# DLRM tower with a two-layer interaction network: unrolled VectorE and ScalarE programs, a first tile in plain fp32, and a third split K-tile in layer 1

**Profiler page.** The page is one execution under the profiler, slowest core; times in us unless marked ns, Lnnn a source line. Parts: engine busy times, 40 slices in busy tenths (PEclk is TensorE's granted clock), DMA queues, the critical chain, the costliest instruction groups (busy, mean ns, idle before and its releaser), DMA issues.

```text
span 938.2 us, 18854 instructions
## 1 busy us (share of the span) xinstructions
PE 893.8 (95%) x3664; PEld 669.4 (71%) x3664; DVE 801.4 (85%) x2452; ACT 700.6 (75%) x2289; POOL 733.2 (78%) x408
## 2 busy tenths in 40 slices
PE   4699999999999999999999999999999999999998
PEld 2376777776768777676877767677776767777674
DVE  6689987988989798898979889897988989798992
ACT  2377887787878778787878878787887878788773
POOL 6758888877988888897988889888777777767771
PEclk9899999999999999999999999999999999999999
DMA  8022221111222211122221112222111121211100
GB/s 312 13 57 57 57 57 51 34 43 42 57 57 56 54 34 45 40 56 57 56 56 34 44 39 56 57 56 56 32 42 34 53 55 53 54 34 42 32 1 0
DMA packets 34088, 48.40 MB, mean 52 GB/s; under 512 B 11201, under 2 KB 13809, under 8 KB 33874
## 3 DMA queue, kind: packets, MB, share of 16 engines
q1 hardware_dynamic: 30322, 45.76, 17.2%
q0 software_dynamic: 3680, 1.89, 1.2%
HBM read 9.00 MB, written 0.00 MB: 10 GB/s over the span
## 4 chain that ended last, share of the span: by engine, by line
PE 85%; DVE 9%; issue 5%; DMA 1%; DVEq 1%; ACT 0%; SPq 0%
PE bank L932 24%; PE bank L934 22%; PE bank L933 22%; PE acc L917 6%; DVE small_rows L747 4%; PE acc L908 2%; PE acc L909 2%; PE acc L911 2%; PE x_bank L862 1%; DVE small_rows L741 1%; PE acc L902 1%; PE bank L995 1%; DMA k_of_sb<-in_k_of 1%; PE bank L833 1%; DVE rolled L612 1%
## 5 line engine op out<-in xcount | busy, mean ns | idle before, releaser
L404 POOL TENSOR_TENSOR acc_p<-acc_p,terms 128x1024 f32<-128x1024 f32 x223 | 535.9, 2403 | 146.5 <-ACT terms L541 143.0
L541 ACT ACTIVATE terms<-bank,scale 128x128 f32<-128x128 f32 x1792 | 508.6, 390 | 131.4 <-PE bank L934 124.7
L747 DVE SCALAR_TENSOR_TENSOR small_rows<-bank,scale,small_rows 128x128 f32<-128x128 f32 x1920 | 535.8, 343 | 65.1 <-PE bank L934 63.8
L932 PE MATMUL bank<-w_hi,cur_hi 128*128 128x512 f32 x1024 | 436.3, 426 | 20.7 <-DVE small_rows L747 19.3
L934 PE MATMUL bank<-w_hi,cur_lo 128*128 128x512 f32 x1024 | 404.9, 395 | 0.0
L933 PE MATMUL bank<-w_lo,cur_hi 128*128 128x512 f32 x1024 | 404.8, 395 | 0.0
L932 PEld LDWEIGHTS bank<-w_hi,cur_hi 128*128 128x128 f32 x1024 | 192.4, 188 | 100.7 <-DVE small_rows L747 49.0
L933 PEld LDWEIGHTS bank<-w_lo,cur_hi 128*128 128x128 f32 x1024 | 192.7, 188 | 55.3 <-issue 14.8
L934 PEld LDWEIGHTS bank<-w_hi,cur_lo 128*128 128x128 f32 x1024 | 192.4, 188 | 46.2
L541 ACT ACTIVATE acc_p<-bank,scale 128x128 f32<-128x128 f32 x256 | 72.8, 371 | 10.1 <-PE bank L934 10.1
L683 DVE TENSOR_TENSOR acc<-rolled,x_bank 96x512 f32<-96x512 f32 (+1 forms) x62 | 42.5, 686 | 39.1 <-issue 37.2
(11 more groups left out here) (94 smaller groups left out, 486.5 us busy)
## 6 DMA issues: line engine op xcount, KB each, us to landing
rolled<-x_rep SPq DMA_DIRECT2D x496, 64.0 KB, 2.1
rolled<-x_rep SPq DMA_DIRECT2D x31, 192.0 KB, 2.6
w<-in_w SPq DMA_DIRECT2D x1, 2048.0 KB, 12.8
w_top_sb<-in_w_top SPq DMA_DIRECT2D x2, 512.0 KB
next_rows<-in_tbl,next_ids POOLq DMA_INDIRECT x64, 2.4
small_ids<-in_small_ids SPq DMA_DIRECT2D x1, 832.0 KB, 4.9
rows<-in_tbl,ids_sb POOLq DMA_INDIRECT x51, 2.7
small_rows<-in_small_rows SPq DMA_DIRECT2D x1, 704.0 KB, 9.2
```

The lines of the kernel that those rows point to most:

```text
L404: nc.gpsimd.tensor_tensor(acc4_p[:, par], acc4_p[:, par], terms[:, place], ALU.add).then_inc(s_added_p, 1)
L541: last = nc.scalar.activation(dest[:, c, hh], bank[:, N2 * hh:N2 * (hh + 1)], ACT.Copy, scale=scale[:, par, h, d:d + 1])
L747: nc.vector.scalar_tensor_tensor(out=total, in0=src, scalar=x_h, in1=total, op0=ALU.mult, op1=ALU.add).then_inc(s_added_v, 1)
L932: nc.tensor.matmul(bank[:], hi, w2_hi[:, g], start=True, stop=False)
```

**Timings so far.**

| | before |
|---|---|
| median of 3 runs | 940.49 us (939.66 to 941.11) |
| the profiled execution's own time | 940.06 us |
| its span | 938.2 us |
| TensorE (PE) busy | 893.8 us, 95% |
| VectorE (DVE) busy | 801.4 us, 85% |
| ScalarE (ACT) busy | 700.6 us, 75% |
| GpSimd (POOL) busy | 733.2 us, 78% |
| mean granted TensorE clock | 0.996 of full speed |

**Computes.**

```python
    def _cin_forward(inputs, filters):          # inputs: (512, 32, 32)
        x0 = inputs
        prev = inputs
        outs = []
        for W in filters:                       # (1, 32*32, 128), (1, 32*128, 128)
            z = jnp.einsum('bhd,bmd->bhmd', x0, prev)
            b, h, m, d = z.shape
            z = z.reshape(b, h * m, d)
            cur = jnp.einsum('bpd,pn->bnd', z, W[0])
            cur = jax.nn.relu(cur)
            prev = cur
            outs.append(cur)
        result = jnp.concatenate(outs, axis=1)
        return jnp.sum(result, axis=-1)
...
    e = jnp.stack([tbl_f[ids[:, f]] for f in range(32)], axis=1)   # (512, 32, 32)
    z = _L0_rec_ref(e, L0_rec_filter_0, L0_rec_filter_1)
    h = jnp.concatenate([z.reshape(z.shape[0], -1), dense_ctx], axis=1)
    h = jnp.maximum(h @ W_top1 + b_top1, 0.0)   # 272 -> 512
    h = jnp.maximum(h @ W_top2 + b_top2, 0.0)   # 512 -> 256
    y = h @ W_top3
    return y
```

**Modification.** The pair loops of VectorE and ScalarE become Python loops, so that both programs are straight lines; TensorE, GpSimd and SyncE keep theirs. The first tile's five K-tiles are multiplied in plain fp32 into `z1_first` and with `w1` as it is; its order is 4, 2, 0, 1, 3, and the rounding of the first layer's weights and of the dense operands moves into the first tiles. From the second tile on, K-tile j = 1 is split too: its product stands in a bank of the mixing rotation, in a use of its own at step 7, from which ScalarE rounds it and VectorE takes the rest. The steps of the layer-1 work are laid anew, and the rotation is six banks over 66 uses.

```diff
@@ -58,7 +58,8 @@
 EARLY = 13
 LATE_TILES = 5
 GATHER_TILES = 8
-WARM = 6
+WARM = 4
+FIRST_ORDER = [4, 2, 0, 1, 3]
 SMALL_ROWS = 10 * P
 CHUNKS = 3
 K1T = 3
@@ -68,24 +69,28 @@
 STAGE = 5
 X_T = 12
 X_REP = 13
-PRODUCT = [20, 23, 19, 24, 16]
+PRODUCT = [17, 21, 19, 25, 16]
 FEW_HI = 17
 FEW_LO = 18
-WHOLE = 2
-Z1_HI = {2: 20, 3: 25}
-Z1_LO = {2: 22, 3: 26}
-LAYER1 = [24, 25, 26, 28, 28]
-CUR1_HI = 28
-CUR1_LO = 29
-SUM1 = 30
+WHOLE = 1
+Z1_HI = {1: 22, 2: 20, 3: 26}
+Z1_LO = {1: 23, 2: 22, 3: 27}
+LAYER1 = [24, 26, 26, 29, 29]
+CUR1_HI = 29
+CUR1_LO = 30
+SUM1 = 31
 SCALE = 31
 SUM2 = 12
-USES = [(p, s, way) for p in range(2) for s in range(STEPS) for way in range(WAYS)]
-ROUNDS = [6, 6, 6, 5, 6, 6, 6, 5, 6, 6, 6]
-BANK_OF = [bank for banks in ROUNDS for bank in range(banks)]
+Z_AT = 7
+USES = []
+for p in range(2):
+    for s in range(STEPS):
+        USES += [(p, s, "z")] * (s == Z_AT) + [(p, s, way) for way in range(WAYS)]
+BANKS = 6
+BANK_OF = [n % BANKS for n in range(len(USES))]
 TERMS = 4
...
         terms = sb("terms", [P, TERMS, ED, HG, N2])
+        z1_first = terms[:, 0:J * COLS // (ED * HG * N2) + 1].rearrange(
+            "p t c k n -> p (t c k n)")[:, 0:J * COLS].rearrange("p (j c) -> p j c", j=J)
         acc4_p = sb("acc4_p", [P, 2, ED, HG, N2])
...
-        banks = [ps(f"bank{i}") for i in range(max(ROUNDS))]
+        banks = [ps(f"bank{i}") for i in range(BANKS)]
         acc1 = ps("acc1")
         x_bank = ps("x_bank")
-        by_age = [x_bank] + [banks[k] for k in BANK_OF[-max(ROUNDS):]]
+        by_age = [x_bank] + [banks[k] for k in BANK_OF[-BANKS:]]
         banks_h1, banks_h2, bank_y = by_age[0:4], by_age[4:6], by_age[6]
...
         def whole_z1(tile, j):
-            if j == 2:
-                return acc1[:]
-            return (x_bank if due(tile) else first_x_bank)[:]
+            if j == 1:
+                return bank_of((tile - 1) % 2, Z_AT, "z")[:]
+            return acc1[:] if j == 2 else x_bank[:]
...
             return masked[:, start:start + small[n] * D].rearrange("b (k d) -> b k d", d=D)
-        def over_pairs(eng, pair_of_tiles):
-            pair_of_tiles(-1)
-            pair_of_tiles(0)
-            with eng.Fori(1, LAST) as pair:
+        def over_pairs(pair_of_tiles):
+            for pair in range(-1, LAST + 1):
                 pair_of_tiles(pair)
-            pair_of_tiles(LAST)
         def layer1_work(pair, p, s, at):
@@ -311,6 +316,26 @@
                 part = part.rearrange("p o c -> p (o c)")
             return eng.scalar_tensor_tensor(out=part, in0=src, scalar=0.0, in1=part,
                                             op0=ALU.max, op1=ALU.add)
+        def bank_free(eng, tile, p, s, way):
+            n = USES.index((p, s, way))
+            for back in range(1, 2 * len(USES)):
+                p_was, s_was, way_was = USES[(n - back) % len(USES)]
+                was = tile - p + p_was - 2 * -((n - back) // len(USES))
+                if isinstance(was, int) and was < -2:
+                    return
+                is_used = live(was + 1) and live(was) if way_was == "z" else live(was)
+                if is_used and BANK_OF[(n - back) % len(USES)] == BANK_OF[n]:
+                    break
+            else:
+                return
+            if way_was == "z":
+                eng.wait_ge(s_z1_lo[1], was + 1)
+            elif way_was == 0:
+                eng.wait_ge(s_added_v, UNITS * was + HG * (s_was + 1))
+            else:
+                eng.wait_ge(s_terms, STEPS * was + s_was + 1)
...
                     s_rolled[J - 1], 16)
-                for j in (2, 0, 1, 3):
+                for j in (0, 2, 1, 3):
                     if again:
...
@@ -465,12 +490,22 @@
             for g in range(0, G, 2):
                 nc.scalar.activation(w2_hi[:, g:g + 2], w2[:, g:g + 2], ACT.Copy).then_inc(
                     s_w2_hi, 1)
-            act.wait_ge(s_w1, 1)
-            nc.scalar.activation(w_few[:], w1[0:FEW, J - 1], ACT.Copy).then_inc(s_w_few_hi, 1)
-            nc.scalar.activation(w1_hi[:], w1[:, WHOLE:J - 1], ACT.Copy).then_inc(s_w1_hi, 1)
-            act.wait_ge(s_dense_in, DENSE_IN)
-            nc.scalar.activation(dense_f[:], dense[:], ACT.Copy).then_inc(s_dense_hi, 1)
-            nc.scalar.activation(w_dense_f[:], w_dense[:], ACT.Copy).then_inc(s_dense_hi, 1)
+            def round_w1():
+                act.wait_ge(s_w1, 1)
+                nc.scalar.activation(w_few[:], w1[0:FEW, J - 1], ACT.Copy).then_inc(s_w_few_hi, 1)
+                nc.scalar.activation(w1_hi[:], w1[:, WHOLE:J - 1], ACT.Copy).then_inc(s_w1_hi, 1)
+            def round_dense():
+                act.wait_ge(s_dense_in, DENSE_IN)
+                nc.scalar.activation(dense_f[:], dense[:], ACT.Copy).then_inc(s_dense_hi, 1)
+            def round_w_dense():
+                act.wait_ge(s_dense_in, DENSE_IN)
+                nc.scalar.activation(w_dense_f[:], w_dense[:], ACT.Copy).then_inc(s_dense_hi, 1)
             def stage(tile, pair, p):
...
@@ -503,15 +538,13 @@
             def few_hi(tile):
                 act.wait_ge(s_z_few, tile + 1)
-                if due(tile):
-                    act.wait_ge(s_l1, J * tile)
+                act.wait_ge(s_l1, J * tile)
                 nc.scalar.activation(few[:], acc1[0:FEW], ACT.Copy).then_inc(s_few_hi, 1)
             def round_z1(tile, j):
                 act.wait_ge(s_z1[j], tile + 1)
-                if due(tile):
-                    act.wait_ge(s_l1, J * (tile - 1) + j + 1)
+                act.wait_ge(s_l1, J * tile)
                 nc.scalar.activation(z1_hi[:, j - WHOLE], whole_z1(tile, j), ACT.Copy).then_inc(
                     s_z1_hi[j], 1)
...
                             copy_x(tile, par)
                         for tile, _, _ in layer1_work(pair, p, s, FEW_HI):
-                            few_hi(tile)
+                            if due(tile):
+                                few_hi(tile)
                         for j in Z1_HI:
                             for tile, _, _ in layer1_work(pair, p, s, Z1_HI[j]):
-                                round_z1(tile, j)
+                                if due(tile):
+                                    round_z1(tile, j)
                         for tile, _, par in layer1_work(pair, p, s, CUR1_HI):
                             relu_hi(tile, par)
...
                                             s_dense_f, 1)
-            dve.wait_ge(s_w_few_hi, 1)
-            nc.vector.tensor_tensor(w_few[2 * F:], w1[2 * F:FEW, J - 1],
-                                    w_few[2 * F:].bitcast(F32), ALU.subtract).then_inc(
-                                        s_w_few, 1)
-            dve.wait_ge(s_w1_hi, 1)
-            nc.vector.tensor_tensor(w1_lo[:], w1[:, WHOLE:J - 1], w1_hi[:].bitcast(F32),
-                                    ALU.subtract).then_inc(s_w1_lo, 1)
-            for n in range(G // 2 - 1):
-                rest_of_w2(n)
+            def rests_of_w1():
+                dve.wait_ge(s_w_few_hi, 1)
+                nc.vector.tensor_tensor(w_few[2 * F:], w1[2 * F:FEW, J - 1],
+                                        w_few[2 * F:].bitcast(F32), ALU.subtract).then_inc(
+                                            s_w_few, 1)
+                dve.wait_ge(s_w1_hi, 1)
+                nc.vector.tensor_tensor(w1_lo[:], w1[:, WHOLE:J - 1], w1_hi[:].bitcast(F32),
+                                        ALU.subtract).then_inc(s_w1_lo, 1)
+            rest_of_w2(0)
             dve.wait_ge(s_zeroed, 2)
             def product1(tile, j):
                 few_rows = j == J - 1
                 rows = slice(0, FEW if few_rows else P)
-                if due(tile):
-                    shifted, x = rolled[rows, j], x_bank[rows]
-                    dve.wait_ge(s_rolled[j], 16 * (1 if few_rows else Q) * tile)
-                    if few_rows:
-                        dve.wait_ge(s_few, tile)
-                        dve.wait_ge(s_sum1, tile)
-                    elif j < WHOLE:
-                        dve.wait_ge(s_l1, J * (tile - 1) + j + 1)
-                else:
-                    shifted, x = banks_rolled[j][rows], x_first[rows]
+                done = s_z_few if few_rows else s_z1[j]
+                if not due(tile):
                     dve.wait_ge(s_x_rep, 1)
                     dve.wait_ge(s_first[j], 1)
-                if j == 2:
-                    dve.wait_ge(s_few, tile + 1)
-                if j == 3:
+                    nc.vector.tensor_tensor(z1_first[rows, j], banks_rolled[j][rows],
+                                            x_first[rows], ALU.mult).then_inc(done, 1)
+                    return
+                dve.wait_ge(s_rolled[j], 16 * (1 if few_rows else Q) * tile)
+                if few_rows:
+                    dve.wait_ge(s_sum1, tile)
+                    dest = acc1[rows]
+                elif j < WHOLE:
+                    dve.wait_ge(s_l1, J * (tile - 1) + j + 1)
+                    dest = z1[:, j]
+                elif j == 1:
```

(103 more changed lines are left out.)

**Predicted.** The prediction took TensorE to bound the stream of tiles. Gains of 28 us (loop turns), 5 us (third split) and 6 us (plain first tile), 39 us, less 3 us given back, led to 904 us, range 894 to 919 us.

**After the run.** New time over old: 0.9759, so faster.

| | before | after |
|---|---|---|
| median | 940.36 us (4 runs, 939.66 to 941.11) | 917.91 us (4 runs, 915.28 to 919.68) |
| ratio to before | 1 | 0.9759 (95% interval 0.9728 to 0.979) |
| the profiled execution: own time, span | 940.06, 938.2 us | 916.17, 914.4 us |
| VectorE busy | 801.4 us | 815.8 us |
| mean granted TensorE clock | 0.996 | 0.993 |

The kernel is 2.4% faster, by 22.4 us. The waits of the kernel after, from 100 to 880 us, answer to the earlier trace rows: total, times, longest. All rows of VectorE and TensorE's matmuls are here; the 37.2 us of issue on VectorE are gone.

A forecast was written before the change was run, and what follows sets the result against it.

The forecast's parts named there:

- The turns: VectorE's loop turns between pairs of tiles: without them TensorE saves 13 or 14 turns at 2.1 us, 28 us.
- The third split: Layer 1 from the second tile: three passes of 0.23 us replace a 0.86 us product, 0.16 us less in 31 tiles, 5 us.
- The plain first tile: First tile in plain fp32: rounding and rests leave the chain between 35.14 and 46.64 us, an estimated 6 us gained.
- The 3 us given back to VectorE's fullness: Every tile: one more subtraction, one more rounding, a bank lost for a while; VectorE's backlog sometimes holds up a bank, 3 us.
- The rival: Stream of tiles: VectorE, nearly full and stopped at each rounding, sets over 27.3 us a tile, 945 us; chance of slower 0.04.

**Why the prediction was right in direction and range, and 14 us too low.**

The main cause of the outcome is that VectorE's loop has gone. At each turn VectorE stood still for 2.8 to 2.9 us, longer than the banks that TensorE can fill ahead of it, and TensorE lost 2.2 us: tiles with a turn took 28.41 us and the others 26.20. With VectorE's loop alone laid out, and nothing else of the change, the kernel took 909.8 us against 940.7, and with ScalarE's too 910.3 us; the whole change took 917.9 us. The forecast was 904 us from 894 to 919: the direction and the main term were understood, but that the time is still inside the range is in part luck, as it lies 1.1 us below the upper end, and two of its four runs, at 919.7 us, lie above it.

- **The turns, 13 or 14 at 2.1 us, 28 us: right.** In the trace after, 13 turns of 2.18 us are gone, 28 us; laid out alone, the loops give 30.3 us, since all the tiles became 0.07 us shorter as well. That TensorE's own loop costs nothing was right: with it left in place TensorE was busy for all of the 200 us from 100 to 300 us.
- **The third split (K-tile 1 of layer 1 as three fp32r products in place of one in fp32), a gain of 0.16 us a tile, 5 us: wrong in sign.** This is the step that failed. The sum priced it on TensorE alone (0.86 us of fp32 product against three passes of 0.23 us). It needs one subtraction more on VectorE and a bank of the rotation, and its product was put in front of the sums for whose bank TensorE waits: one pass a tile starts 0.51 us after the one before it and not 0.23 us. The tiles take 26.36 us with it; with the split undone they take 26.13 us and the kernel 909.4 us, 8.6 us less. With the subtraction and the bank kept and only the product one step later on VectorE they take 26.12 us: the order was the loss, and even without it the split is no better than two split K-tiles. Why the 0.16 us don't come stays open; TensorE was busy the whole time in both.
- **The plain first tile, 6 us: the start was right, the sum was not.** `cur_lo` of the first tile comes 7.6 us sooner, and tiles 1 and 2 take 5.6 us more. With the split undone, plain first tile and deferred rests are worth 1.0 us together, which is within the spread of the runs. The prediction named the deferred rests as load on VectorE in the first pair, and gave them no price. They now run beside GpSimd's additions, and where they meet one they are long. In the kernel after, this was the rest of `w_dense`: 2.73 us, with TensorE standing 3.35 us in tile 2 where it stood 1.79 before; taken five steps later it was 0.68 us, and tile 2 fell from 32.3 to 30.2 us. (`w_few` missed the additions in the kernel after and took 0.28 us; why tile 1 is 2.3 us longer there was not measured by itself.) With the split undone it was `w_few` too, 2.04 us. With that kernel's rests of the layers' weights back ahead of the first tile, tile 1 went from 28.6 to 25.2 us, but the first `cur_lo` came 2.4 us later, and the kernel took 910.7 us against 909.4: within the spread of the runs. The early start was not had for nothing in either.
- **The 3 us given back to VectorE's fullness** were the right idea and too small. VectorE was busy 51.8 of 55 us where the same stretch had 48.7, but that stretch holds one sum of layer 2 that took 3.3 us for 0.68 (1.4 us on tile 15); over 12 steady tiles, from 494.61 to 811.06 us, it was busy 290.1 of 316.5 us. So it was not full; it did its work in the wrong order for one bank a tile. Tile 31 took 29.7 us, and 27.9 with the split undone. The long sum in VectorE's timeline:

```profile
436.58 3.32 DVE L317 SCALAR_TENSOR_TENSOR sum<-small_rows,sum 128x512 f32<-128x512 f32 x1
```

- **The rival, VectorE nearly full and setting a pace of over 27.3 us a tile, 945 us,** did not come: the steady tile stayed at 26.4 us.

In medians, step by step from the kernel before: both loops laid out -30.3 us, plain first tile with its deferred rests -1.0 us, third split +8.6 us; that is 22.7 us off 940.6, the 917.9 us measured. Forecast were -28, -6, and -5 us with 3 us given back.

In the kernel after, the rests of the dense operands show what a late subtraction costs TensorE. VectorE's timeline:

```profile
79.30 2.73 DVE L688 TENSOR_TENSOR w_dense_f<-w_dense,w_dense_f 32x512 fp32r<-32x512 f32 x1
82.06 0.69 DVE L739 TENSOR_TENSOR z_lo<-acc,z_hi 128x512 fp32r<-128x512 f32 x1
```

GpSimd's:

```profile
76.31 5.17 POOL L429 TENSOR_TENSOR acc_p<-acc_p,terms 128x1024 f32<-128x1024 f32 x2
```

and TensorE's, whose last column is the idle time before:

```profile
82.89 2.04 PE L960 MATMUL acc<-z,w 128*128 128x512 f32 x2 [3.35 <-DVE z_lo L739]
...
86.02 0.63 PE L975 MATMUL bank<-w_hi,cur_hi 128*128 128x512 f32 x1
...
88.27 0.39 PE L975 MATMUL bank<-w_hi,cur_hi 128*128 128x512 f32 x1
```

The subtraction of 32 x 512 elements ends at 82.03 us, 0.55 us after GpSimd's additions (81.48). TensorE stands for 3.35 us, and then its granted clock is down to the lower level of 1.2 GHz (0.61 and 0.71 of full speed as means over the 5 us from 80 and from 85): a pass takes 0.63 us in place of 0.40 until 88 us. Tile 2 took 32.3 us, 3.3 us more than before. A stall of this length is paid partly a second time in the clock.

**What to carry to other kernels.**

Look for idle time of kind "issue" that comes back once a turn of a loop: it costs what is left after the buffers between the engines have covered their part, and laying out the one loop that shows it took 30 us of 940 here. Price a change on every engine and buffer that it touches: a product that is 0.16 us cheaper on TensorE made each tile 0.23 us longer, because one product that VectorE forms for it stood in front of the sums that free a bank. And work moved out of an idle prologue into the steady stream can cost several times its old duration there, so compare the gain at the start with the length of the first tiles.

**What the runs showed of the hardware.**

- The turn of a loop cost VectorE 2.8 to 2.9 us, and ScalarE and TensorE nothing that could be seen. The instruction queue carried 80 packets before, 34 with VectorE's loop laid out, and 53 with ScalarE's laid out too, and each of the 13 idle spells, like other parts of a turn, has one such packet in it; both speak for VectorE's body being fetched again at every turn. The Trainium skill, "Runtime: NRT & Kernel Launch", section "Instruction fetch mechanics", says that a taken branch to code outside the two pages held forces a fetch before the engine goes on; the packets and the idle time agree. That the fetch is the whole of the 2.8 to 2.9 us was not measured by itself.
- Subtractions on VectorE with both inputs in SBUF ended 0.16 to 0.55 us after the GpSimd addition that ran beside them, and took 2.04 us for 0.28 and 2.73 us for 0.68 (the same subtraction five steps later). Those with an input in PSUM kept 0.68 us throughout (`cur_lo`, 32 times, 673 to 691 ns). The Trainium skill, "SBUF — State Buffer", section "Who interferes with whom", says that a VectorE instruction with two SBUF inputs contends with a GpSimd instruction that reads SBUF, that the ports they share are an exclusive lock, and that the order of issue decides which of the two waits. The traces agree that they meet, and that VectorE then ends just after GpSimd. They don't show the order: two VectorE instructions (3.32 and 3.48 us for 0.68 and 0.56) begin 0.35 and 0.63 us before the addition in the records, and were long all the same.
